# The last layer of a fused four-layer kernel on Trainium2: who adds the first group's residual, when the experts' shifts enter the sums, and what the experts are ranked by

## The chip, the cores and the metric

The kernel runs on the 8 cores of one Trainium2 chip. Each core computes one sequence of the batch (256 tokens of width 128) and shares nothing with the others. The metric is the device time of the slowest core in microseconds.

## What is computed

A stack of four layers in float32, each as x = x + layernorm(layer(layernorm(x))): a gated delta-rule attention, a small per-column network, a causal softmax attention with 16 heads, and a mixture of 8 experts. The change touches the last one only:

```python
def _L1_ffn_ref(hidden_states, Wg, We, be):          # 8 experts, TOP_K = 2
    x = hidden_states.reshape(T, H)
    probs = jax.nn.softmax(x @ Wg, axis=-1)
    top_vals, top_idx = jax.lax.top_k(probs, TOP_K)
    gates = top_vals / jnp.sum(top_vals, axis=-1, keepdims=True)
    expert_out = jnp.einsum('th,ehd->etd', x, We) + be[:, None, :]
    tok = jnp.arange(T)[:, None]
    sel = expert_out[top_idx, tok, :]
    out = jnp.sum(gates[..., None] * sel, axis=1)
    return out.reshape(B, S, H)
```

`be` is one shift vector per expert. The result of the layer is normalised and added to the residual stream.

## The kernel before

The 256 tokens are two groups of 128 (one token to a partition), group 0 and group 1. The order of the work on each engine is written out by hand: every engine has one list of calls (TensorE L755 to L813, ScalarE L1188 to L1259, VectorE L1612 to L1669), and semaphores join them. An engine works its list strictly in order, so a call whose input is late holds up everything behind it.

TensorE's products go to eight PSUM banks, which `Banks` hands out in turn (L49 to L94): `begin` (L329) takes the next bank and waits until its last reader is done.

For a group g the last layer goes like this, by the names in the code:

1. `attn_out(g)` (L709 to L723): a product of the bias row (one row deep, L717) and eight of the attention's output matrix (L722). VectorE takes the moments from PSUM (L112, L114), ScalarE makes the reciprocal root in two steps (L118, L120), VectorE adds to `x_res` (L1441), takes the moments again, and writes the normalised tokens `xn` (L125).
2. `moe_norm(g)`: TensorE turns `xn` (L340), ScalarE copies it out (L958). `moe_logits(g)`: the product with the gate matrix, 8 columns (L733). `moe_experts(g)`: two products of 512 columns, four experts each (L740), into two banks.
3. `moe_top(g)` on VectorE: row maximum (L1554) and difference to it (L1555). `moe_exp(g)`: ScalarE's exponential in place (L1181). `moe_ranks(g)`: three instructions compare each expert's probability with every other one (L1565, L1567, L1568), four more turn the ranks into gates (L1570 to L1573).
4. `moe_mix(g, i, ...)` on VectorE: eight instructions, one for each expert, weight the 128 columns of its product by its gate and sum them in two accumulators, even and odd experts (L1583, L1586).
5. The experts' shifts: TensorE turns the gates (`moe_gates`, L746), ScalarE copies them out (L1185), TensorE multiplies them with the 8 rows of `be` (`moe_shift`, L752), and `moe_out(g)` on VectorE adds that product to the sum (L1595), adds the two accumulators (L1598) and takes the moments (L112, L114).
6. `moe_add(g)` on VectorE: take the collected shift off `x_res` (L1605), normalise the sum (L125), add it (L1610). Then SyncE stores the group (L849), which has waited for that at L848.

Around the change the lists read, on VectorE: the moments and output of `attn1`, `moe_mix(0, 0, 0, 2)`, `norm_output(norm_m, 1)`, `moe_mix(0, 0, 2, 4)`, `moe_mix(0, 1, 4, 8)`, `moe_top(1)`, `moe_out(0)`, `moe_ranks(1)`, `moe_add(0)`, `moe_mix(1, ...)`, `moe_out(1)`, `moe_add(1)`; on TensorE: `attn_out(1)`, `moe_experts(0)`, `moe_gates(0)`, `moe_norm(1)`, `moe_shift(0)`, `moe_logits(1)`, `moe_experts(1)`, `moe_gates(1)`, `moe_shift(1)`. GpSimd's list ends long before that with a mask (L946). The step that `moe_gates` on TensorE waits for is a count of VectorE's steps:

```python
                def moe_gates(g):
                    ps = begin(f"gT{g}")
                    pe.wait_ge(gating, GATING * (g + 1))
                    nc.tensor.matmul(ps[0:EXPERTS, 0:PART], gates[g][:], ident[:], start=True, stop=True
                                     ).then_inc(banks.filled(f"gT{g}"), 1)
```

Of the kernel before, what the change touches and what calls it, by code (L numbers as in the profile page):

```python
# [131 lines left out]
def sandwich(nc, ins, out):  # L132
    with ExitStack() as ctx:
        def sb(name, shape):
            return ctx.enter_context(nc.sbuf_tensor(name, shape, F32))
# [35 lines left out]
        wg, be_rows = sb("wg", [PART, EXPERTS]), sb("be_rows", [EXPERTS, WIDTH])  # L171
# [60 lines left out]
        gatesT = [sb(f"gatesT{g}", [EXPERTS, PART]) for g in range(2)]  # L232
# [29 lines left out]
        stored = sem("stored")  # L262

        def half(h):
            return slice(h * BANK, (h + 1) * BANK)
# [53 lines left out]

        GATING = 8  # L320


        with nc.Block() as block:
            @block.tensor
            def _(pe):
# [417 lines left out]
                def moe_gates(g):  # L743
                    ps = begin(f"gT{g}")
                    pe.wait_ge(gating, GATING * (g + 1))
                    nc.tensor.matmul(ps[0:EXPERTS, 0:PART], gates[g][:], ident[:], start=True, stop=True  # L746
                                     ).then_inc(banks.filled(f"gT{g}"), 1)

                def moe_shift(g):
                    ps = begin(f"be{g}")  # L750
                    pe.wait_ge(*banks.used_at(f"gT{g}"))
                    nc.tensor.matmul(ps[:, 0:WIDTH], gatesT[g][:], be_rows[:], start=True, stop=True  # L752
                                     ).then_inc(banks.filled(f"be{g}"), 1)
# [51 lines left out]
                attn_out(1)  # L805
                moe_experts(0)
                moe_gates(0)
                moe_norm(1)
                moe_shift(0)
                moe_logits(1)  # L810
                moe_experts(1)
                moe_gates(1)
                moe_shift(1)  # L813

            @block.sync
            def _(sp):
# [15 lines left out]
                for dst, name in ((wg, "wg"), (be_rows, "be")):  # L832
                    sp.dma_start(dst[:], ins[name]).then_inc(in_moe, 16)
# [19 lines left out]
            def _(pool):  # L853
# [86 lines left out]
                for C in (1, 2):  # L940
# [6 lines left out]
                                        compare_op=ALU.is_ge, fill=MASKED, base=0, channel_multiplier=1).then_inc(bias_masked, 1)  # L947

            @block.scalar
            def _(act):  # L950
# [232 lines left out]
                def moe_gates(g):  # L1183
                    act.wait_ge(*banks.filled_at(f"gT{g}"))
                    nc.scalar.activation(gatesT[g][:], banks.tile(f"gT{g}")[0:EXPERTS, 0:PART], ACT.Copy  # L1185
                                         ).then_inc(banks.used(f"gT{g}"), 1)
# [67 lines left out]
                moe_gates(0)  # L1254
# [3 lines left out]
                moe_gates(1)  # L1258
# [3 lines left out]
            def _(dve):  # L1262
# [295 lines left out]
                def moe_probs(g):  # L1558
                    dve.wait_ge(m_exped, g + 1)

                def moe_ranks(g):
                    square = [PART, EXPERTS, EXPERTS]
                    mine, other = prob[g][:].unsqueeze(2).to_broadcast(square), prob[g][:].unsqueeze(1).to_broadcast(square)

                    step(nc.vector.tensor_tensor(above[g][:], other, mine, ALU.subtract))  # L1565
                    dve.wait_ge(made, 8)
                    step(nc.vector.tensor_tensor(above[g][:], above[g][:], before[:], ALU.is_gt))  # L1567
                    step(nc.vector.tensor_reduce(rank[g][:], above[g][:], AX_X, ALU.add))  # L1568

                    step(nc.vector.scalar_tensor_tensor(chosen[g][:], rank[g][:], float(TOP), prob[g][:], ALU.is_lt, ALU.mult))  # L1570
                    step(nc.vector.tensor_reduce(row_sum[g][:], chosen[g][:], AX_X, ALU.add))
                    step(nc.vector.reciprocal(row_sum[g][:], row_sum[g][:]))
                    step(nc.vector.tensor_scalar(gates[g][:], chosen[g][:], row_sum[g][:], None, ALU.mult))  # L1573
# [18 lines left out]
                def moe_out(g):  # L1592
                    total = mixed[g][0]
                    dve.wait_ge(*banks.filled_at(f"be{g}"))
                    nc.vector.tensor_tensor(total[:], total[:], banks.tile(f"be{g}")[:, 0:WIDTH], ALU.add  # L1595
                                            ).then_inc(banks.used(f"be{g}"), 1)
                    dve.wait_ge(*banks.used_at(f"be{g}"))
                    nc.vector.tensor_tensor(total[:], total[:], mixed[g][1][:], ALU.add).then_inc(delta_out, 1)  # L1598
                    dve.wait_ge(delta_out, 2 * g + 1)
                    norm_mo.run_moments(dve, g, total[:])  # L1600

                def moe_add(g):
                    total = mixed[g][0]
                    dve.wait_ge(shifted, shifts[0])
                    nc.vector.tensor_scalar(x_res[:, g, :], x_res[:, g, :], shift[g][:], None, ALU.subtract).then_inc(shifted, 1)  # L1605
                    shifts[0] += 1
                    dve.wait_ge(shifted, shifts[0])
                    norm_mo.run_output(dve, g, delta[g][:], total[:]).then_inc(delta_out, 1)
                    dve.wait_ge(delta_out, 2 * g + 2)
                    nc.vector.tensor_tensor(x_res[:, g, :], x_res[:, g, :], delta[g][:], ALU.add).then_inc(res_moe, 1)  # L1610
# [40 lines left out]
                moe_probs(0)  # L1651
                moe_ranks(0)
                normalise(1, 1)
# [18 lines left out]
def laid_out(np, a):  # L1672
# [11 lines left out]
    def column(w):  # L1684
# [22 lines left out]
        "wg": a["L1_ffn_Wg"], "we": a["L1_ffn_We"].transpose(1, 0, 2).reshape(WIDTH, -1), "be": a["L1_ffn_be"],  # L1707
# [27 lines left out]
```

## Time and profile before

| what | value |
|---|---|
| time, median of 3 runs | 171.07 us (170.45 to 171.35) |
| the profiled execution's own time | 170.9 us |
| span of its slowest core (core 4) | 169.0 us |
| spans of the eight cores | 166.6 to 169.0 us |
| mean granted TensorE clock of core 4 | 0.914 |
| busy, TensorE products | 129.2 us, 76% |
| busy, VectorE | 99.5 us, 59% |
| busy, ScalarE | 88.3 us, 52% |
| busy, GpSimd | 43.6 us, 26% |

The span runs from a core's first instruction to its last; the time of the execution is 1.9 us above the longest span. Busy shares are means over stages that are bound by different engines, so they say little on the last 18 us, which is all that the change touches; for these the chain of waits and the instructions in order of time are read. The clock of TensorE is granted at 1.00 or 0.50 of full speed, and a mean between these says for how much of the time it was low. A row of the timeline reads: start in us from the span's start, time in us, engine, source line, operation, output and inputs with shapes, how many; in brackets how long the engine had been idle, and what ended that.

### The profile page before, as it was taken

What the parts mean: (1) busy time and instruction counts of PE and PEld (TensorE: products, weight loads), DVE (VectorE), ACT (ScalarE), POOL (GpSimd) and SP (SyncE); (2) the same over time, 40 slices, a digit from 0 to 9 for tenths busy, and PEclk for the clock granted to TensorE, in tenths of its full rate; (3) what the DMA queues carried; (4) which work ended last, traced back from release to release, by engine and by line L of the source; (5) the groups of instructions that cost most, each with busy time, mean ns of one, the idle gap of its engine ahead of it and who ended that gap; (6) DMA issues with size and microseconds to landing.
All of it is one profiled execution on the core that took longest, in us unless ns stands there. A gap on an engine that the chain in (4) does not pass through costs nothing.

```text
span 169.0 us, 4313 instructions; the slowest of 8 cores (166.6 to 169.0 us)
## 1 busy us (share of the span) xinstructions
PE 129.2 (76%) x1714; PEld 97.3 (58%) x1714; DVE 99.5 (59%) x296; ACT 88.3 (52%) x267; POOL 43.6 (26%) x40
## 2 busy tenths in 40 slices
PE   0590693998699599999628968988998969996920
PEld 0470551532165599897617967957977858973300
DVE  3368698999999522447961151376355354616883
ACT  3345459996125764225652549189616968422201
POOL 7100549999940994600000000000000000000000
PEclk9999569999789879999995699999999999999585
DMA  4998999703700000000000000000000000000000
GB/s 91 218 289 298 296 299 304 250 6 121 255 0 0 8 4 4 0 4 4 0 0 4 0 0 2 4 2 0 4 0 0 0 4 2 0 0 0 4 16 16
DMA packets 5415, 10.59 MB, mean 63 GB/s; under 512 B 1098, under 2 KB 3732, under 8 KB 5268
## 3 DMA queue, kind: packets, MB, share of 16 engines
q1 hardware_dynamic: 5396, 10.32, 20.3%
q8 instruction: 14, 0.23, 0.6%
q14 instruction: 5, 0.04, 0.1%
HBM read 10.19 MB, written 0.13 MB: 61 GB/s over the span
## 4 chain that ended last, share of the span: by engine, by line
PE 46%; DVE 32%; ACT 12%; issue 6%; DMA 2%; DVEq 0%; ACTq 0%
PE psum L515 8%; PE psum L704 6%; DVE psum L1357 5%; DVE D L1353 5%; PE psum L427 4%; PE psum L656 4%; ACT yk_yq L1163 3%; DVE yk_yq L1289 3%; PE psum L639 2%; PE psum L722 2%; PE psum L534 2%; PE psum L627 2%; DVE mixed L1586 2%; DMA x_res<-in_x 2%; DVE yk_yq L1524 2%
## 5 line engine op out<-in xcount | busy, mean ns | idle before, releaser
L427 PE MATMUL psum<-M_tiles,xnT_pad 128*64 128x512 f32 x64 | 16.4, 640 | 5.3 <-POOL M_tiles L891 2.9
L1163 ACT ACTIVATE yk_yq<-yk_yq,least 128x128 f32<-128x128 f32 (+1 forms) x32 | 14.2, 445 | 4.6 <-DVEq L1530 4.5
L1524 DVE CUSTOM_DVE_ANT_0 yk_yq<-psum,BK 128x128 f32<-128x128 f32 (+1 forms) x32 | 10.2, 355 | 5.0 <-PE psum L680 2.7
L427 PEld LDWEIGHTS psum<-M_tiles,xnT_pad 128*64 128x64 f32 x64 | 4.3, 139 | 13.0 <-issue 9.5
L1357 DVE TENSOR_TENSOR psum<-psum,D 128x31 f32<-128x31 f32 (+15 forms) x31 | 10.8, 349 | 1.1
L704 PE MATMUL psum<-D,T_tiles 128*128 128x64 f32 x96 | 11.2, 274 | 0.0
L1353 DVE TENSOR_TENSOR D<-D,psum 128x31 f32<-128x31 f32 (+15 forms) x31 | 10.5, 338 | 1.1
L704 PEld LDWEIGHTS psum<-D,T_tiles 128*128 128x128 f32 x96 | 11.0, 192 | 0.0
L515 PE MATMUL psum<-V,D 64*64 64x64 f32 x256 | 9.6, 227 | 0.0
L958 ACT ACTIVATE M_tiles<-psum 128x512 f32<-128x512 f32 x7 | 4.0, 592 | 10.5 <-PE psum L534 6.8
L891 POOL TENSOR_TENSOR M_tiles<-M_tiles,wqkv 128x1024 f32<-128x1024 f32 x4 | 9.3, 2365 | 0.3 <-POOLq L885 0.3
L656 PE MATMUL psum<-xnT_pad,wqkv 128*128 128x128 f32 x64 | 8.2, 280 | 1.2 <-ACT xnT_pad L958 1.2
L515 PEld LDWEIGHTS psum<-V,D 64*64 64x64 f32 x256 | 8.7, 141 | 0.2
L691 PE MATMUL psum<-ident,yk_yq 128*128 128x128 f32 x48 | 7.0, 276 | 2.0 <-ACT yk_yq L1163 2.0
L656 PEld LDWEIGHTS psum<-xnT_pad,wqkv 128*128 128x128 f32 x64 | 7.5, 192 | 1.7 <-ACT xnT_pad L958 1.5
L392 PE MATMUL psum<-yk_yq 64*32 64x64 f32 x128 | 3.9, 311 | 5.7 <-ACT yk_yq L997 5.7
L680 PE MATMUL psum<-D 64*128 64x128 f32 x96 | 7.0, 285 | 1.1 <-DVE D L1505 1.1
L1172 ACT ACTIVATE T_tiles<-psum 128x256 f32<-128x256 f32 (+1 forms) x16 | 7.2, 477 | 0.5 <-PE psum L691 0.5
L680 PEld LDWEIGHTS psum<-D 64*128 64x128 f32 x96 | 5.8, 187 | 2.7 <-DVE D L1505 1.3
L1505 DVE COPY D<-psum 128x512 f32<-128x512 f32 x6 | 4.1, 690 | 5.6 <-PE psum L656 5.3
L691 PEld LDWEIGHTS psum<-ident,yk_yq 128*128 128x128 f32 x48 | 5.4, 143 | 3.3 <-issue 3.2
L1143 ACT ACTIVATE T_tiles<-psum,ffn_shift,ffn_cols 128x128 f32<-128x128 f32 x16 | 6.0, 463 | 2.4 <-PE psum L627 2.4
(225 smaller groups left out, 307.3 us busy)
## 6 DMA issues: line engine op xcount, KB each, us to landing
M_tiles<-in_v_taps SPq DMA_DIRECT2D x1, 2048.0 KB, 11.8
BK<-in_distance_rows SPq DMA_DIRECT2D x1, 2048.0 KB, 21.3
wqkv<-in_wv SPq DMA_DIRECT2D x1, 512.0 KB, 6.0
wz<-in_wz SPq DMA_DIRECT2D x1, 512.0 KB, 13.8
win_rep<-in_win_rep SPq DMA_DIRECT2D x1, 512.0 KB
w_out<-in_wout_rep SPq DMA_DIRECT2D x1, 512.0 KB
wout<-in_wout SPq DMA_DIRECT2D x1, 512.0 KB, 14.5
BK<-in_wp SPq DMA_DIRECT2D x1, 512.0 KB, 15.5
```

The source lines that it names most:

```text
L427: last = nc.tensor.matmul(banks.tile(f"v{C}")[side(s), :], xnT_pad[:, C * SP + tap:(C + 1) * SP + tap], by_half(wv_taps[:, tap, :], s), st ...
L515: last = nc.tensor.matmul(ps(s)[:, own(n, r)], weights(s, n, r), right[side(s), own(n, r)], start=first and (n, r) == OWN_ORDER[0], stop=l ...
L656: last = nc.tensor.matmul(ps[:, j * PART:(j + 1) * PART], w[:, c:c + PART], axT[g][:], start=True, stop=True)
L680: last = nc.tensor.matmul(banks.tile(f"s{g}{i}")[:, c:c + PART], qT[g][at, tile, :], kT[b][at, tile, :], start=True, stop=True)
L691: last = nc.tensor.transpose(ps[:, e * TOKENS + b * PART:e * TOKENS + (b + 1) * PART], probs[j % AHEAD][:, e, c], ident[:])
L704: last = nc.tensor.matmul(ps[:, head(n)], PT[:, m, b * PART:(b + 1) * PART], AV[b][:].rearrange("p j n -> p (j n)")[:, head(m)], start=(b ...
L891: nc.gpsimd.tensor_tensor(wv_taps[:, tap, :], wv_taps[:, tap, :], wqkv[:, 2 * KEYS:], ALU.mult).then_inc(v_scaled, 1)
L1163: last = nc.scalar.activation(piece, piece, ACT.Exp, scale=-1.0, bias=least[j % AHEAD][:, e:e + 1], accum_out=sums[g][:, pair(j).start + 2 ...
L1172: nc.scalar.activation(PT[:, pair(j), cols], banks.tile(f"P{g}{j}")[:] .rearrange("p (e n) -> p e n", e=2)[:, :, cols], ACT.Copy).then_inc ...
L1353: nc.vector.tensor_tensor(part, B_ch[:, r, r + 1:CH].unsqueeze(1).to_broadcast(size), T_ch[:, 0:r + 1, r].unsqueeze(2).to_broadcast(size), ...
L1357: nc.vector.tensor_tensor(below, below, part, ALU.subtract).then_inc(T_steps, 1)
L1524: last = nc.vector.tensor_tensor_reduce(probs[j % AHEAD][:, e, 0:cols], banks.tile(name)[:, e * TOKENS:e * TOKENS + cols], bias[:, pair(j) ...
```

## The change

- `x_res` of group 0 gets its last residual from GpSimd: three instructions at the end of GpSimd's list (take off the shift, normalise, add), with a semaphore `first_out` of their own, for which SyncE waits before it stores group 0. VectorE's `moe_add(0)` is gone.
- The experts' shifts are loaded as one row of 1024 numbers and put into the banks of the experts by two products each, one row deep and 512 columns wide (`moe_shifts`), ahead of the experts' products, which now add to what is there. The turning of the gates, its copy, the product with `be` and the addition of its result are gone.
- The ranks are taken from the differences to the row maximum (`lead`) and not from the exponentials, so the comparison doesn't wait for ScalarE. `moe_ranks(1)` stands ahead of `moe_out(0)`, the new `moe_gates(1)` behind it.

```diff
@@ TensorE @@
-                def moe_experts(g):
-                    pe.wait_ge(in_we, 16)
-                    for i in range(2):
-                        ps = begin(f"e{g}{i}")
-                        nc.tensor.matmul(ps[:], mxT[g][:], we[:, half(i)], start=True, stop=True
+                def moe_shifts(g):
+                    pe.wait_ge(in_moe, 32)
+                    for i in range(2):
+                        ps = begin(f"e{g}{i}")
+                        nc.tensor.matmul(ps[:], ones[:], be_row[:, half(i)], start=True, stop=False)
+
+                def moe_experts(g):
+                    pe.wait_ge(in_we, 16)
+                    for i in range(2):
+                        nc.tensor.matmul(banks.tile(f"e{g}{i}")[:], mxT[g][:], we[:, half(i)], start=False, stop=True
                                          ).then_inc(banks.filled(f"e{g}{i}"), 1)
...
                 attn_out(1)
+                moe_shifts(0)
                 moe_experts(0)
-                moe_gates(0)
+                moe_shifts(1)
                 moe_norm(1)
-                moe_shift(0)
                 moe_logits(1)
                 moe_experts(1)
-                moe_gates(1)
-                moe_shift(1)
@@ SyncE @@
-                for dst, name in ((wg, "wg"), (be_rows, "be")):
+                for dst, name in ((wg, "wg"), (be_row, "be")):
                     sp.dma_start(dst[:], ins[name]).then_inc(in_moe, 16)
...
                 for g in range(2):
-                    sp.wait_ge(res_moe, g + 1)
+                    sp.wait_ge(*((first_out, 3), (res_moe, 1))[g])
                     sp.dma_start(out[g * PART:(g + 1) * PART, :], x_res[:, g, :]).then_inc(stored, 16)
@@ GpSimd, at the end @@
+                pool.wait_ge(shifted, 5)
+                pool.wait_ge(m_normed, 1)
+                nc.gpsimd.tensor_scalar(x_res[:, 0, :], x_res[:, 0, :], shift[0][:], None, ALU.subtract).then_inc(first_out, 1)
+                pool.wait_ge(delta_out, 1)
+                pool.wait_ge(norm_mo.moments, 2)
+                pool.wait_ge(norm_mo.roots, 2)
+                nc.gpsimd.tensor_scalar(delta[0][:], mixed[0][0][:], norm_mo.mv[0][:, 0:1], norm_mo.rstd[0][:], ALU.subtract, ALU.mult
+                                        ).then_inc(first_out, 1)
+                pool.wait_ge(first_out, 2)
+                nc.gpsimd.tensor_tensor(x_res[:, 0, :], x_res[:, 0, :], delta[0][:], ALU.add).then_inc(first_out, 1)
@@ ScalarE @@
-                    nc.scalar.activation(prob[g][:], prob[g][:], ACT.Exp).then_inc(m_exped, 1)
+                    nc.scalar.activation(prob[g][:], lead[g][:], ACT.Exp).then_inc(m_exped, 1)
...
                 norm_m.run_root(act, 1)
-                moe_gates(0)
                 keep_norm("mT", 1)
                 moe_exp(1)
                 norm_mo.run_root(act, 0)
-                moe_gates(1)
                 norm_mo.run_root(act, 1)
@@ VectorE @@
-                    nc.vector.tensor_scalar(prob[g][:], logits, row_max[g][:], None, ALU.subtract
+                    nc.vector.tensor_scalar(lead[g][:], logits, row_max[g][:], None, ALU.subtract
                                             ).then_inc(banks.used(f"logits{g}"), 1)
...
-                    mine, other = prob[g][:].unsqueeze(2).to_broadcast(square), prob[g][:].unsqueeze(1).to_broadcast(square)
+                    mine, other = lead[g][:].unsqueeze(2).to_broadcast(square), lead[g][:].unsqueeze(1).to_broadcast(square)
+                    dve.wait_ge(*banks.used_at(f"logits{g}"))
...
+                def moe_gates(g):
+                    dve.wait_ge(m_exped, g + 1)
                     step(nc.vector.scalar_tensor_tensor(chosen[g][:], rank[g][:], float(TOP), prob[g][:], ALU.is_lt, ALU.mult))
...
                 def moe_out(g):
                     total = mixed[g][0]
-                    dve.wait_ge(*banks.filled_at(f"be{g}"))
-                    nc.vector.tensor_tensor(total[:], total[:], banks.tile(f"be{g}")[:, 0:WIDTH], ALU.add
-                                            ).then_inc(banks.used(f"be{g}"), 1)
-                    dve.wait_ge(*banks.used_at(f"be{g}"))
                     nc.vector.tensor_tensor(total[:], total[:], mixed[g][1][:], ALU.add).then_inc(delta_out, 1)
...
-                moe_probs(0)
                 moe_ranks(0)
+                moe_gates(0)
...
                 moe_mix(0, 1, 4, 8)
                 moe_top(1)
+                moe_ranks(1)
                 moe_out(0)
-                moe_probs(1)
-                moe_ranks(1)
-                moe_add(0)
+                moe_gates(1)
                 moe_mix(1, 0, 0, 4)
                 moe_mix(1, 1, 4, 8)
                 moe_out(1)
```

## Rows read from the trace of the kernel before

**Rows 1.** Spans and mean granted clocks of two of the eight cores.

```profile
core 0: 166.9 us, clock 0.919
core 4: 169.0 us, clock 0.914
```

**Rows 2.** Timeline, core 4: VectorE from group 1's first mixing to the end.

```profile
154.96 0.60 DVE L1583 TENSOR_SCALAR mixed<-psum,gates 128x128 f32<-128x128 f32 x2
155.61 0.35 DVE L125 TENSOR_SCALAR xn<-x_res,n_moe_mv,n_moe_rstd 128x128 f32<-128x128 f32 x1
...
157.96 0.17 DVE L1554 TENSOR_REDUCE row_max<-psum 128x1 f32<-128x8 f32 x1
158.16 0.23 DVE L1555 TENSOR_SCALAR prob<-psum,row_max 128x8 f32<-128x8 f32 x1
158.30 0.28 DVE L1595 TENSOR_TENSOR mixed<-mixed,psum 128x128 f32<-128x128 f32 x1
...
158.62 0.29 DVE L1598 TENSOR_TENSOR mixed<-mixed 128x128 f32<-128x128 f32 x1
...
159.27 0.18 DVE L114 BATCH_NORM_AGGREGATE n_moe_out_mv<-n_moe_out_stats 128x2 f32<-128x6 f32 x1
159.37 0.19 DVE L1565 TENSOR_TENSOR above<-prob 128x64 f32<-128x64 f32 x1
...
160.11 0.17 DVE L1570 SCALAR_TENSOR_TENSOR chosen<-rank,prob 128x8 f32<-128x8 f32 x1
...
160.71 0.23 DVE L1573 TENSOR_SCALAR gates<-chosen,row_sum 128x8 f32<-128x8 f32 x1
160.97 0.29 DVE L1605 TENSOR_SCALAR x_res<-x_res,shift 128x128 f32<-128x128 f32 x1
...
161.89 0.60 DVE L1583 TENSOR_SCALAR mixed<-psum,gates 128x128 f32<-128x128 f32 x2
...
164.50 0.29 DVE L1595 TENSOR_TENSOR mixed<-mixed,psum 128x128 f32<-128x128 f32 x1
164.82 0.29 DVE L1598 TENSOR_TENSOR mixed<-mixed 128x128 f32<-128x128 f32 x1
...
166.74 0.29 DVE L1610 TENSOR_TENSOR x_res<-x_res,delta 128x128 f32<-128x128 f32 x1
```

**Rows 3.** Timeline, core 4: TensorE over the same stretch.

```profile
150.24 0.48 PE L717 MATMUL psum<-bp_row,ones 1*128 1x128 f32 x2
...
150.65 2.05 PE L722 MATMUL psum<-BK,M_tiles 128*128 128x128 f32 x16
...
152.54 1.88 PE L740 MATMUL psum<-BK,xnT_pad 128*128 128x512 f32 x4
...
156.01 0.33 PE L340 MATMUL psum<-ident,xn 128*128 128x128 f32 x1 [1.28 <-DVE xn L125]
...
156.76 0.36 PE L733 MATMUL psum<-wg,xnT_pad 128*128 128x8 f32 x2
...
156.97 3.66 PE L740 MATMUL psum<-BK,xnT_pad 128*128 128x512 f32 x4
```

**Rows 4.** The experts' products, L740: ns of one record (least, median, most) and their starts.

```profile
L740 PE MATMUL psum<-BK,xnT_pad x8: 592/814/1122, 152.5 to 159.6; 128*128 128x512 f32 x8
```

**Rows 5.** Timeline, group 0's logits: from TensorE's product to VectorE.

```profile
143.99 0.36 PE L733 MATMUL psum<-wg,xnT_pad 128*128 128x8 f32 x2
...
144.38 0.17 DVE L1554 TENSOR_REDUCE row_max<-psum 128x1 f32<-128x8 f32 x1 [2.75 <-PE psum L733]
```

**Rows 6.** Windows, core 4: busy of PE, PEld, DVE, ACT, POOL; then granted clock, DMA.

```profile
154.00:156.00 2.00, 0.73 (x3) 0.10 (x2) 1.78 (x8) 0.65 (x3) 0.00 (x0) 1.00 0.00 0
157.00:160.00 3.00, 3.00 (x6) 1.04 (x5) 2.65 (x13) 0.69 (x3) 0.00 (x0) 0.51 0.03 5
```

**Rows 7.** Two lines' instructions: GpSimd's L937 and VectorE's L1372, ns and starts.

```profile
L937 POOL TENSOR_TENSOR D<-T_tiles,chunk_tiles x2: 1249/1770/2292, 55.0 to 58.5; 128x512 f32<-128x512 f32 x2
L1372 DVE SCALAR_TENSOR_TENSOR T_tiles<-chunk_tiles,of_chunk,T_tiles x1: 1283/1283/1283, 54.9 to 54.9; 128x1024 f32<-128x1024 f32 x1
```

More of the change, by code:

```diff
@@ L170, in sandwich @@
         bp_row = sb("bp_row", [1, WIDTH])
-        wg, be_rows = sb("wg", [PART, EXPERTS]), sb("be_rows", [EXPERTS, WIDTH])
+        wg, be_row = sb("wg", [PART, EXPERTS]), sb("be_row", [1, EXPERTS * WIDTH])
         minus_A = sb("minus_A", [PART, 2])
@@ L231, in sandwich @@
         above = [sb(f"above{g}", [PART, EXPERTS, EXPERTS]) for g in range(2)]
-        gatesT = [sb(f"gatesT{g}", [EXPERTS, PART]) for g in range(2)]
+        lead = [sb(f"lead{g}", [PART, EXPERTS]) for g in range(2)]
         mixed = [[sb(f"mixed{g}{i}", [PART, WIDTH]) for i in range(2)] for g in range(2)]
@@ L261, in sandwich @@
         m_normed, gating, m_exped, mixing = sem("m_normed"), sem("gating"), sem("m_exped"), sem("mixing")
-        stored = sem("stored")
+        first_out, stored = sem("first_group_out"), sem("stored")
         def half(h):
@@ L318, in pair @@
             return slice(first, first + 3, 2)
-        GATING = 8
         with nc.Block() as block:
@@ L738, in moe_experts @@
                     for i in range(2):
-                        ps = begin(f"e{g}{i}")
-                        nc.tensor.matmul(ps[:], mxT[g][:], we[:, half(i)], start=True, stop=True
+                        nc.tensor.matmul(banks.tile(f"e{g}{i}")[:], mxT[g][:], we[:, half(i)], start=False, stop=True
                                          ).then_inc(banks.filled(f"e{g}{i}"), 1)
[L743 to L753, printed above, removed]
                 tail_turn(1)
@@ L1180, in moe_exp @@
                     act.wait_ge(*banks.used_at(f"logits{g}"))
-                    nc.scalar.activation(prob[g][:], prob[g][:], ACT.Exp).then_inc(m_exped, 1)
[L1183 to L1186, printed above, removed]
+                    nc.scalar.activation(prob[g][:], lead[g][:], ACT.Exp).then_inc(m_exped, 1)
                 norm_delta.run_root(act, 0)
@@ L1554, in moe_top @@
                     step(nc.vector.tensor_reduce(row_max[g][:], logits, AX_X, ALU.max))
-                    nc.vector.tensor_scalar(prob[g][:], logits, row_max[g][:], None, ALU.subtract
+                    nc.vector.tensor_scalar(lead[g][:], logits, row_max[g][:], None, ALU.subtract
                                             ).then_inc(banks.used(f"logits{g}"), 1)
-                def moe_probs(g):
-                    dve.wait_ge(m_exped, g + 1)
                 def moe_ranks(g):
                     square = [PART, EXPERTS, EXPERTS]
-                    mine, other = prob[g][:].unsqueeze(2).to_broadcast(square), prob[g][:].unsqueeze(1).to_broadcast(square)
+                    mine, other = lead[g][:].unsqueeze(2).to_broadcast(square), lead[g][:].unsqueeze(1).to_broadcast(square)
+                    dve.wait_ge(*banks.used_at(f"logits{g}"))
                     step(nc.vector.tensor_tensor(above[g][:], other, mine, ALU.subtract))
@@ L1593, in moe_out @@
                     total = mixed[g][0]
-                    dve.wait_ge(*banks.filled_at(f"be{g}"))
-                    nc.vector.tensor_tensor(total[:], total[:], banks.tile(f"be{g}")[:, 0:WIDTH], ALU.add
-                                            ).then_inc(banks.used(f"be{g}"), 1)
-                    dve.wait_ge(*banks.used_at(f"be{g}"))
                     nc.vector.tensor_tensor(total[:], total[:], mixed[g][1][:], ALU.add).then_inc(delta_out, 1)
-                    dve.wait_ge(delta_out, 2 * g + 1)
+                    dve.wait_ge(delta_out, g + 1)
                     norm_mo.run_moments(dve, g, total[:])
@@ L1608, in moe_add @@
                     norm_mo.run_output(dve, g, delta[g][:], total[:]).then_inc(delta_out, 1)
-                    dve.wait_ge(delta_out, 2 * g + 2)
+                    dve.wait_ge(delta_out, 3)
                     nc.vector.tensor_tensor(x_res[:, g, :], x_res[:, g, :], delta[g][:], ALU.add).then_inc(res_moe, 1)
@@ L1706, in laid_out @@
         "bp": a["L1_attn_bp"][None], "distance_rows": np.tile(rows[:, None, :], (1, PART, 1)),
-        "wg": a["L1_ffn_Wg"], "we": a["L1_ffn_We"].transpose(1, 0, 2).reshape(WIDTH, -1), "be": a["L1_ffn_be"],
+        "wg": a["L1_ffn_Wg"], "we": a["L1_ffn_We"].transpose(1, 0, 2).reshape(WIDTH, -1), "be": a["L1_ffn_be"].reshape(1, -1),
     }
```

## Prediction, on record before the changed kernel was run

> **What bounds the kernel now.** I read first the spans: core 4 sets the time with 169.0 us, and core 0, with the same list of work, is done 2.1 us earlier [rows 1]. The change touches only the last 18 us, so next I read the chain of waits there, and then the instructions in order of time. From about 155 us on the chain lies on VectorE almost without a gap: from group 1's first mixing instruction at 154.96 to the last addition, which ends at 167.03, VectorE leaves no pause that another engine fills, except the one for the last normalisation's root [rows 2]. TensorE has all of group 0's experts' products done early, then waits 1.28 us for `xn` of group 1, and has room again after the second experts' products [rows 3]. So what counts is (a) how much work leaves VectorE's list behind 155 us and (b) whether anything that VectorE needs comes later than before.
>
> The sum is made against the profiled execution (170.9 us), which stands 0.17 us below the median of the runs (171.07 us). About 0.5% of the time, 0.86 us, is what a measurement of this kernel can tell from no change.
>
> **What leaves VectorE.** Three pieces, by the distances between starts [rows 2]. The addition of the shifts' product in group 0: 158.30 to 158.62, 0.32 us. `moe_add(0)`: from 160.97 to 161.89, 0.92 us. The same addition in group 1: 164.50 to 164.82, 0.32 us. Together 1.56 us, all on the path.
>
> **What comes back by order.** Before, L1595 could start 0.14 us after L1555, which it doesn't read. Now the first comparison reads what L1555 writes and must wait for its end: 0.25 us (0.23 and some 0.02 for the semaphore), so 0.11 more. Ranking by the differences instead of the exponentials takes a wait for ScalarE away, but before that wait was covered by `moe_out(0)`, which lay between: worth 0 by itself. In the new order the exponential has the three comparisons, the addition and the moments as its cover, some 1.5 us for an instruction of 0.2; without them that much would come back. In group 0 the ranks lie in a stretch where VectorE waits for the attention's products anyway: 0.
>
> **What TensorE is given.** The turning of the gates and the small product go; they ran in pauses, worth 0 on the path but for the VectorE additions counted above. New are two shift products ahead of each pair of experts' products, and both pairs stand ahead of the turning of group 1's `xn`. One experts' record takes 0.59 us at the least [rows 4], four in a row take 1.88 [rows 3], so (1.88 - 0.59) / 3 = 0.43 us from one to the next, two records a product: 0.86 us, at full clock. For a product of the same 512 columns but one row deep the trace has no row. The bounds: nothing, or an experts' product at half clock, (3.66 - 1.12) / 3 x 2 = 1.69 us [rows 3, 4]. The nearest rows say that a shallow product is not cheaper: the bias product, one row deep, holds TensorE for 0.41 us (150.24 to 150.65), where one of 128 rows with as many columns takes (152.54 - 150.65) / 8 = 0.24 [rows 3]. I take 0.86.
>
> **The new times.** The first shift product starts where `moe_experts(0)` did, 152.54. Two of them: 154.26. The first bank is complete at 154.26 + 0.43 + 0.59 = 155.28, so VectorE's first mixing moves from 154.96 to some 155.3, and `xn` of group 1 from 155.61 to some 155.95; it ends at 156.3. TensorE isn't ready for it: experts until 155.98, the second pair of shifts until 157.70. The turning starts at about 157.75 where it started at 156.01. That is the wait that the change makes: 1.4 us behind work that isn't needed yet. From the turning to the logits' product it is 0.75 us [rows 3], from there to the row maximum 0.39 [rows 5]: 158.89. VectorE, pushed back by 0.35, would be there at 158.31, so it now stands for 0.58 us. The maximum is 0.93 later than its 157.96.
>
> From the maximum to the mixing of group 1 it was 3.93 us (157.96 to 161.89). Now: 0.20 to the difference, 0.25 to the comparisons, 0.74 for them (159.37 to 160.11), 0.65 from L1598 to the second moment instruction, 0.10 to the next, 0.60 for choice and gates (160.11 to 160.71), 0.26 to the mixing: 2.80 us [rows 2]. The mixing starts at 161.69, 0.20 earlier. Its products are there: they follow the logits' product by 0.2, so from 158.7, and the second bank would be full at 162.6 even at half clock (158.7 + 3.66 + 0.2), while it is needed at 163.0. Mixing takes 2.61 (161.89 to 164.50), then L1598 follows at once: 164.30 instead of 164.82. All behind it is unchanged. **Sum: 1.56 - 0.11 = 1.45 us off VectorE's path, 0.93 given back by TensorE's queue: -0.52 us**, so 170.4 against the profiled 170.9, and 170.5 against the median.
>
> **GpSimd.** Its three instructions wait in a list where nothing stands behind them; behind SyncE's wait for them stands the store of group 1. L1598 of group 0 comes at 158.89 + 1.19 = 160.08, and from L1598 to the last addition it is 1.92 us on VectorE [rows 2], so some 162.0. One GpSimd instruction with four times the elements took 1.25 us, and 2.29 where it was held up [rows 7]; two of these and the hold-up end by 165.6 at the worst. Store 1 isn't due before 166.5. Covered: 0. The shifts' load is 4 KB as before, and needed only in this last stage: 0.
>
> **A rule against the change.** L937 took 2.29 us instead of 1.25 the one time that it started while VectorE's L1372, with two inputs from SBUF, was running from 54.9 to 56.2 [rows 7]: one of the two engines stood still for the other. Work put on GpSimd beside a busy VectorE may so come back as waits of VectorE. The Trainium skill, page "SBUF — State Buffer", section "SBUF: two separate sides", states that the two share a pair of ports by an exclusive lock, held for a whole instruction, against VectorE instructions with two SBUF inputs or in a two-port mode. By that rule the mixing instructions, which read PSUM and one SBUF tile, wouldn't be held; the case is a rival below.
>
> **Rivals.**
> - *The clock falls under the shift products* (slower). In core 4 the granted clock went from 1.00 to 0.51 at about 157, after TensorE had been busy for 0.73 of 2 us [rows 6]; before, nothing on the path noticed. In the new order the shifts and the turning are on it. Each product ahead of the turning at 1.2 GHz costs 0.83 more. Past one such product there is no gain (0.52 / 0.83 = 0.6), and if it falls with `moe_experts(0)`, four of them give +3.3 - 0.5: 173.9; with the second pair only, +1.1: 172.2. For it: shallow products may not hold the clock. Against: TensorE has no pause any more from 152.5 to 157.7, where it had one. The Trainium skill, "TensorE: Matmul & The Clock Gate", section "What's actually happening", has the clock throttled by default and released by activity, which speaks for full clock here.
> - *The queue costs nothing*: shift products that stream faster than the experts', or a turning that gets ahead. Then the whole 1.45 is gained: 169.6. Against it the 0.41 us of the bias product.
> - *GpSimd holds VectorE up*: two instructions, at most 1.25 us each, 0.31 by a quarter of the elements, against the mixing: +0.62, so 171.2; with the upper bound 173.
> - *It is decided elsewhere.* Cores with the same work differ by 2.1 us [rows 1], and the runs by 0.9. Either sign, up to 1 us.
>
> **How the numbers follow.** The forecast, 0.5 us less than 171.07, so 170.5: 0.58. Clock: 0.13. No queue cost: 0.12. GpSimd: 0.07. Elsewhere: 0.10. Faster by over 0.5% (below 170.2): all of the second rival, 0.04 of the last and 0.06 of the forecast's own spread: 0.22. Slower (above 171.9): 0.12 of the clock's case and 0.04 of the last: 0.16. Within: 0.62. The range reaches down to the second rival, 169.6, and up to 171.9, which leaves out most of the clock's case.
>
> **What would show it.** Right: L1595, L746, L752 and L1185 gone; group 1's turning 5.2 us behind the first product after L722; VectorE idle before the row maximum, some 0.6 us with the logits' product as releaser, and 0.3 before the first mixing; 2.8 us from the maximum to the next mixing; GpSimd done near 163. Wrong: a turning less than 4 us behind, a clock of 0.5 before 157, or mixing instructions longer than before.

## The result, and the profile after

The changed kernel is slower, where half a microsecond less was forecast: 171.82 us against 171.06 (medians of 20 runs each), ratio 1.0047, 95% interval 1.0026 to 1.0069. That is 0.8 us more, and 1.3 us from the forecast: the time lies inside the stated range, near its upper end of 171.9, but the change went the other way. In some executions the cores of one die run at a lower clock and the time is some per cent longer; ratios, means and tails here leave these out, and with them core 5 of e10's profile.

Two things are read apart, what happens inside the cores' spans and what the time of an execution has outside them.

First, the last stage. It is read best as the distance from `attn_out(1)`'s first product with the output matrix (L722, now L719) to the end of the last addition, called the tail from here on. It is nearly the same in all eight cores of an execution: 16.36 to 16.40 us before, 16.49 to 16.66 changed (medians 16.38 and 16.50). So the tail lost 0.12 us, where the sum had it win 0.52.

Timeline of the changed kernel, core 0 (the slowest), TensorE's, VectorE's and GpSimd's work in the tail (the turning is TensorE's product with `ident`, which transposes):

```profile
150.22 2.05 PE L719 MATMUL psum<-BK,M_tiles 128*128 128x128 f32 x16
152.20 1.98 PE L739 MATMUL psum<-be_row,ones 1*128 1x512 f32 x4
...
154.11 1.98 PE L744 MATMUL psum<-BK,xnT_pad 128*128 128x512 f32 x4
...
155.27 0.61 DVE L1578 TENSOR_SCALAR mixed<-psum,gates 128x128 f32<-128x128 f32 x2 [0.66 <-PE psum L744]
155.80 0.34 DVE L125 TENSOR_SCALAR xn<-x_res,n_moe_mv,n_moe_rstd 128x128 f32<-128x128 f32 x1
...
156.02 1.98 PE L739 MATMUL psum<-be_row,ones 1*128 1x512 f32 x4
...
157.93 0.33 PE L337 MATMUL psum<-ident,xn 128*128 128x128 f32 x1
...
158.89 3.56 PE L744 MATMUL psum<-BK,xnT_pad 128*128 128x512 f32 x4
159.07 0.17 DVE L1549 TENSOR_REDUCE row_max<-psum 128x1 f32<-128x8 f32 x1 [1.07 <-PE psum L730]
...
161.89 0.61 DVE L1578 TENSOR_SCALAR mixed<-psum,gates 128x128 f32<-128x128 f32 x2
161.91 0.79 POOL L946 TENSOR_SCALAR delta<-mixed,n_moe_out_mv,n_moe_out_rstd 128x128 f32<-128x128 f32 x1 [21.65 <-ACT n_moe_out_rstd L120]
...
162.78 0.45 POOL L949 TENSOR_TENSOR x_res<-x_res,delta 128x128 f32<-128x128 f32 x1
...
164.50 0.29 DVE L1589 TENSOR_TENSOR mixed<-mixed 128x128 f32<-128x128 f32 x1
...
166.42 0.29 DVE L1603 TENSOR_TENSOR x_res<-x_res,delta 128x128 f32<-128x128 f32 x1
```

Four things are to be seen. The turning of group 1's `xn` is the last of an unbroken row of TensorE work and starts 7.71 us into the tail, where it started 5.36 in [rows 3]. `xn` was ready at 156.14; it waits 1.8 us. VectorE stands still for 1.07 us before the row maximum, released by the logits' product (L730). From the maximum to group 1's mixing it is 2.82 us (3.93 in [rows 2]), so that part of the change did what it should. And the GpSimd instructions end at 163.23, long before group 1's last addition at 166.42, which its store waits for.

Second, the time outside the spans. The time of an execution minus its longest core's span was 2.0 us before (mean of 22 runs beside e1 to e4, 1.99, from 1.85 to 2.21); in the changed kernel it is 2.50 on the mean of 18 runs, and spread from 1.71 to 3.37. No term of the sum stood for this.

### The profile page after: what moved, and what is told of

It reads as the page before. It is cut to its first block, busy times and chain, and to the rows that moved or that the text cites. A ratio compares the mean times of both kernels' runs of the same rounds, so it can differ in the third digit from the quotient of the medians.

```text
span 168.0 us, 4307 instructions; the slowest of 8 cores (167.0 to 168.7 us)
## 1 busy us (share of the span) xinstructions
PE 131.0 (78%) x1714; PEld 98.2 (58%) x1714; DVE 98.0 (58%) x291; ACT 88.0 (52%) x265; POOL 45.5 (27%) x43
## 4 chain that ended last, share of the span: by engine, by line
PE 44%; DVE 34%; ACT 12%; issue 6%; DMA 2%; DVEq 0%; ACTq 0%
PE psum L512 8%; DVE psum L1352 7%; DVE D L1348 6%; PE psum L701 6%; PE psum L653 4%; ACT yk_yq L1165 3%; DVE yk_yq L1284 3%; PE psum L636 2%; PE psum L719 2%; PE psum L739 2%; PE psum L531 2%; PE psum L624 2%; DMA x_res<-in_x 2%; DVE yk_yq L1519 2%; PE psum L677 2%
## 5 line engine op out<-in xcount | busy, mean ns | idle before, releaser
L942 POOL TENSOR_SCALAR x_res<-x_res,shift 128x128 f32<-128x128 f32 x1 | 0.6, 608 | 67.9 <-DVE xn L125 67.9
L1041 ACT ACTIVATE T_tiles<-psum,tail 128x64 f32<-128x64 f32 x32 | 6.6, 426 | 1.5 <-PE psum L435 1.5
```

## The experiments

All tails below are medians over the cores of the profiled execution (seven in e10); "outside" is the mean over the runs of the time minus the longest span. The kernel before, run beside each group of experiments on the same chip, had 1.97 to 2.00 outside each time.

| kernel | ratio to before (95%) | tail | outside |
|---|---|---|---|
| before | 1 | 16.38 | 1.99 |
| changed | 1.0047 (1.0026, 1.0069) | 16.50 | 2.50 |
| e1 old shifts | 0.992 (0.9891, 0.995) | 15.59 | 1.77 |
| e2 second pair late | 1.0014 (0.999, 1.0039) | 16.12 | 2.35 |
| e3 128-row shifts | 0.9988 (0.9964, 1.0012) | 15.76 | 2.07 |
| e4 shifts alone | 1.0087 (1.0055, 1.012) | 17.27 | 2.68 |
| e5 residual alone | 0.9937 (0.9916, 0.9958) | 15.56 | 1.81 |
| e6 residual on VectorE | 1.0091 (1.0061, 1.0121) | 17.40 | 2.69 |
| e7 128-row, second late | 0.9944 (0.9926, 0.9963) | 15.17 | 2.15 |
| e8 e1 and row loaded | 0.9944 (0.9926, 0.9961) | 15.59 | 1.77 |
| e9 changed again | 1.0047 (1.0017, 1.0078) | 16.49 | 2.75 |
| e10 four waits, TensorE's end | 0.9981 (0.9964, 0.9999) | 16.49 | 1.77 |
| e11 two waits, ScalarE's end | 1.0049 (1.0026, 1.0071) | 16.49 | 2.58 |
| e12 e8 and a spare pair | 0.9907 (0.9874, 0.9941) | 15.59 | 1.79 |
| e13 e7 with four waits | 0.9926 (0.9898, 0.9953) | 15.17 | 1.74 |
| e14 waits at TensorE's start | 1.0058 (1.0026, 1.0091) | 16.50 | 2.50 |
| e15 before, four waits | 1.0012 (0.9983, 1.0041) | 16.36 | 1.99 |
| e16 more waits at the start | 1.0044 (1.0021, 1.0067) | 16.50 | 2.19 |
| e17 two waits, TensorE's end | 0.9991 (0.9969, 1.0013) | 16.49 | 1.80 |

### The parts taken singly: e1, e4, e5, e6

e1, the shifts done as before, the rest as changed:

```diff
-                moe_shifts(0)
                 moe_experts(0)
-                moe_shifts(1)
+                moe_gates(0)
                 moe_norm(1)
+                moe_shift(0)
                 moe_logits(1)
                 moe_experts(1)
+                moe_gates(1)
+                moe_shift(1)
```

> The changed kernel with the experts' shifts done as before (gates turned, small product, one more VectorE addition a group), GpSimd's residual and the ranking by scores kept. Tail = from the first product of attn_out's matrix to the end of the last addition: 16.38 us before, 16.49 changed. Theory 1, TensorE's queue (the two pairs of shift products push group 1's turning back and eat what VectorE gains): tail 16.38 - 0.92 + 0.11 = 15.6 us, so some 0.8 us faster than before, 0.995. Theory 2, the residual on GpSimd holds VectorE up or delays something: tail 16.4 or more, no gain, with longer VectorE instructions beside GpSimd's. Theory 3, the loss of 0.8 us lies outside the tail and comes with GpSimd's part: tail 15.6, but time as the changed kernel's.

Tail 15.59, ratio 0.992: theory 1. GpSimd costs VectorE nothing here. In this kernel the turning is back at 5.36 and VectorE doesn't wait for the row maximum.

e4 has the shifts alone (e6 without the ranking by scores as well):

> The kernel before with the shifts' part of the change alone (ranks from the exponentials, residual of group 0 on VectorE). Theory 1: tail 16.38 - 0.64 + 1.5 (turning 0.9 + 0.7 later, less VectorE's own lag) = 17.3 us, so 0.9 slower than before. Theory 2: tail 16.0 or less, and the kernel is not slower than before.

Tail 17.27, turning at 7.71: the shifts alone lose 0.89 us of tail, though they take two VectorE instructions away.

e5 has the residual on GpSimd alone:

> The kernel before with group 0's residual on GpSimd alone (ranks from the exponentials, shifts as before). If VectorE's list is what bounds the tail and GpSimd holds nothing up: tail 16.38 - 0.92 = 15.46 us, time some 0.9 us below before, 0.995. If GpSimd shares something with VectorE: more than 15.6, with longer mixing instructions.

Tail 15.56 instead of 15.46: 0.82 us gained, faster than before. This is the cheapest edit of the study. The missing 0.10 us stands in one VectorE instruction. Timeline of e5, core 4, GpSimd's normalisation and VectorE's gates:

```profile
159.94 0.79 POOL L956 TENSOR_SCALAR delta<-mixed,n_moe_out_mv,n_moe_out_rstd 128x128 f32<-128x128 f32 x1 [19.53 <-ACT n_moe_out_rstd L120]
...
160.43 0.33 DVE L1585 TENSOR_SCALAR gates<-chosen,row_sum 128x8 f32<-128x8 f32 x1
```

The gates took 0.33 us in all eight cores of e5, where GpSimd was at work, and 0.23 in all eight of the changed kernel and of e1, where GpSimd starts only with the mixing behind them. The port that the prediction's rival named was not tested for it.

e6 takes the residual back to VectorE (`moe_add(0)` ahead of `moe_mix(1, 0, 0, 4)`):

> The changed kernel with group 0's residual back on VectorE (shifts and ranks as changed). Theory 1: tail 16.50 + 0.92 = 17.4 us, and over the kernel with the shifts alone (17.27) +0.11. Time outside the longest span: if it is GpSimd's last instructions that lengthened it (2.5 us in the changed kernel, 2.0 before), 2.0 here; if it goes with the one-row load or products, about 2.6.

Tail 17.40, as worked out; outside 2.69, so GpSimd's instructions are not what lengthened it. Over e4 it is the ranking by scores, 0.13 us longer: no gain of its own.

### The queue of TensorE: e2, e3, e7

e2:

```diff
-                moe_shifts(1)
                 moe_norm(1)
                 moe_logits(1)
+                moe_shifts(1)
                 moe_experts(1)
```

> The changed kernel with the second pair of shift products moved behind group 1's logits. Theory 1: group 1's turning starts 1.6 us earlier, the row maximum no longer waits (VectorE idle before it from 1.07 to under 0.1 us), tail 16.49 - 0.9 = 15.6 us if the clock stays at 1.00 for these products; with the clock at 0.50 under them the first bank of group 1 comes some 1.5 us late and the tail is about 17. Theory 2: tail changes by less than 0.3.

Between the two cases of theory 1. The turning comes at 5.98 and VectorE no longer waits for the maximum, but in seven of eight cores it now waits for group 1's products. Timeline, core 1, VectorE:

```profile
161.84 0.61 DVE L1578 TENSOR_SCALAR mixed<-psum,gates 128x128 f32<-128x128 f32 x2 [0.39 <-PE psum L744]
```

That wait is 0.36 to 0.91 us in the seven; the eighth has none and a tail of 15.56. The experts' products behind the second pair ran with the clock at 0.50, 3.0 to 3.8 us for the pair.

e3 makes the shift products as deep as the experts':

```diff
-        be_row = sb("be_row", [1, EXPERTS * WIDTH])
+        be_row = sb("be_row", [PART, EXPERTS * WIDTH])
...
+                nc.gpsimd.memset(ones_deep[:], 1.0 / PART)
...
-                        nc.tensor.matmul(ps[:], ones[:], be_row[:, half(i)], start=True, stop=False)
+                        nc.tensor.matmul(ps[:], ones_deep[:], be_row[:, half(i)], start=True, stop=False)
```

> The changed kernel with shift products 128 rows deep: every row holds the shifts, the other operand is 1/128 throughout, the same sum. 0.5 MB more are loaded. Theory 1a, a change between stationary operands of one row and of 128 rows costs TensorE 0.1 us on each side (as around the bias product): each pair takes 1.72 instead of 1.91 us, turning 5.2 instead of 5.7 us behind the first shift product, tail 16.0. Theory 1b, it is the change to an accumulating pair or the wait ahead of it: 1.9 a pair as in the changed kernel, tail 16.5. On the clock: if one-row products don't hold it, group 1's experts' products take 1.9 us here (3.56 in the changed kernel's core 0); if it falls for another reason, 2.7 to 3.6 again.

Timeline of e3, core 3, TensorE:

```profile
150.19 2.05 PE L719 MATMUL psum<-BK,M_tiles 128*128 128x128 f32 x16
152.07 1.88 PE L740 MATMUL psum<-be_row,ones_deep 128*128 128x512 f32 x4
153.79 1.88 PE L745 MATMUL psum<-BK,xnT_pad 128*128 128x512 f32 x4
155.51 1.88 PE L740 MATMUL psum<-be_row,ones_deep 128*128 128x512 f32 x4
157.23 0.27 PE L337 MATMUL psum<-ident,xn 128*128 128x128 f32 x1
```

From start to start a pair takes 1.72 us here, exactly what the prediction took, against 1.91 in the changed kernel; with the step from L719 (1.88 against 1.98) the turning is at 7.04 instead of 7.71. Theory 1a, though the price is 0.19 us for each change between a one-row and a 128-row operand (0.09 ahead of the next product and 0.10 between its two records), and the two pairs make four such changes; the second half of the last one falls behind the turning's start. Tail 15.76. Windows of both kernels, core 0 (busy of PE, PEld, DVE, ACT, POOL; granted clock): the changed one first, then e3.

```profile
156.00:158.00 2.00, 2.00 (x6) 0.73 (x5) 1.78 (x7) 0.00 (x0) 0.00 (x0) 1.00 0.00 0
159.00:161.00 2.00, 2.00 (x4) 0.85 (x4) 1.69 (x8) 0.21 (x1) 0.00 (x0) 0.53 0.00 0
```

```profile
156.00:158.00 2.00, 1.59 (x7) 0.90 (x6) 1.13 (x6) 0.49 (x2) 0.00 (x0) 1.00 0.00 0
159.00:161.00 2.00, 0.00 (x0) 0.00 (x0) 1.74 (x9) 0.50 (x2) 1.14 (x2) 1.00 0.01 4
```

In the changed kernel TensorE was busy without a pause up to the end of the turning at 158.26, then idle for 0.41 us ahead of the logits, and its clock fell to the lower level, 1.2 GHz, just behind the start of group 1's experts (0.53 from 159 to 161); in e3, with the same 0.41 us of pause, it stayed at 2.4 GHz until all products were done. Group 1's experts' products took 2.7 to 3.6 us in all eight cores of the changed kernel and 1.96 in all eight of e3. In the kernel before it was one core of eight, the profiled one of [rows 3], that took 3.66; the others took 1.96. In the changed kernel nobody waited for them; in e2 VectorE did.

e7 is e3 with e2's move:

> The 128-row shift products (1/128 throughout the other operand) and the second pair behind group 1's logits. Theory 1 (queue, and the clock that one-row products don't hold): turning at 5.6 us after attn_out's first product, no wait before the row maximum (7.4), clock at 1.00 so that the products are there by 9.3, mixing at 10.2, tail 15.1 us, which would beat the kernel before by 1.3 us and the first experiment's by 0.5. Rival: the clock falls here too, the second mixing waits, tail 15.6 to 16.1.

Tail 15.17, in all eight cores within 0.02; the experts' products 1.88 in all, no wait at either place. The queue and the clock are thus the two things that the shift products did in the tail, and both are gone. But the ratio fell by 0.0056 only, where 1.2 us of tail are 0.007: outside was 2.15, not 2.0.

### The time outside the spans: e8 to e12

e8 is e1 with the shifts also loaded into one row:

> The first experiment's kernel (shifts as before) with the shifts loaded also into one row of 1024 numbers that nothing reads, 4 KB more. Tail 15.6 us either way. Time outside the longest span: it was 2.5 us, and spread from 1.7 to 3.4, in the changed kernel, 1.8 in the first experiment's, 2.0 before, all narrow. If the load into one row is behind it, 2.4 or more with a spread; if it is the one-row products or the order on TensorE, 1.8.

Outside 1.77, from 1.68 to 1.91: not the load.

What else separates the kernels with 2.0 or less from those with more? TensorE's list ended, before, with a wait for VectorE's gates and two small products; the changed list ends with the experts' products, is 4 instructions shorter, and waits for nobody behind the logits. e9 is the changed kernel once more, e10 and e11 lengthen a list by waits that are long satisfied:

```diff
                 moe_experts(1)
+                for _ in range(4):
+                    pe.wait_ge(made, 2)
```

> The changed kernel itself, once more, as the base for the two that follow. Tail 16.5 us; time outside the longest span 2.5 us on the mean, spread from 1.7 to over 3; 0.8 us slower than before.

> The changed kernel with four waits at the end of TensorE's list that are long satisfied, so that TensorE issues as many instructions as before (the changed list has 4 fewer). Tail 16.5. If the time outside the longest span goes with the length of TensorE's list: 2.0 or less and narrow, as before. If it goes with the products themselves or their order: 2.5 with a spread.

> The changed kernel with two satisfied waits at the end of ScalarE's list (which the change made 2 shorter). Tail 16.5. If the time outside the span goes with the length of ScalarE's list: 2.0 or less; if not, 2.5 with a spread.

e9 repeats the result, 1.0047, with 2.75 outside (1.91 to 3.45). e10: 0.9981, outside 1.77 (1.69 to 1.86 in eleven runs). Four waits that compute nothing make the kernel 0.9 us faster than e9. e11: 1.0049, 2.58. So it is TensorE's list, not ScalarE's.

e12 puts a pair of one-row products at the end of e8's list:

> The eighth kernel (shifts as before, the row loaded) with one pair of one-row products into unused banks at the end of TensorE's list, where nothing waits for them. Tail 15.6. If one-row products by themselves lengthen the time outside the span: 2.3 or more with a spread; if it is the list's length or the order, 1.8.

Outside 1.79, tail 15.59: one-row products do not do it by themselves, not even as the last thing in the list.

### Length or end of the list: e14 to e17, and both mended: e13

> The changed kernel with the extra satisfied waits at the start of TensorE's list, where it waits for its first input anyway. Tail 16.5. If what counts is how many instructions TensorE's list holds, and so when the last piece of it is loaded: time outside the longest span 1.8 us, narrow, and all eight cores load the last piece before 165 us. If what counts is what TensorE does at its end: 2.5 to 2.7 with a spread.

> The kernel before with four satisfied waits at the end of TensorE's list. Tail 16.4. Its list is as long as in the kernels with 1.8 us outside the longest span already, but it has 2.0. If the list's length alone sets this: 1.8 to 2.0, no change in time beyond 0.2 us; a gain of 0.8 us as in the changed kernel would speak against the length as the cause there.

> The changed kernel with more satisfied waits at the start of TensorE's list (thirteen in place of one), so that its list is longer than the tenth kernel's; in e14 the extra waits came to only 2 instructions. If the length of the list decides: time outside the longest span 1.8 us and narrow, the last load of TensorE's instructions inside the span in all cores. If it is what stands at the end: 2.5 to 2.75 with a spread.

> The changed kernel with two satisfied waits at the end of TensorE's list, fewer than the four that took the loss away, so that the list is about as long as in e14. If the length decides: 2.5 us outside the longest span with a spread. If it is what stands at the end: 1.8.

The edits are the loop of e10 with other counts and places: 5 and 13 waits in place of the first wait of the list (e14, e16), 2 at the end (e17), 4 at the end of the kernel before (e15). Recorded instructions on TensorE: 3538 changed, 3540 in e14, 3544 in e16, 3541 in e10, 3540 in e17. The crossed cases decide: e17 has e14's length, its waits last, and 1.80 outside (1.73 to 1.84) where e14 has 2.50; e16 has the longest list of these and still 2.19 (1.77 to 2.74), with no gain. What counts is that waits stand behind group 1's experts' products, not the length by itself. That the length has a smaller part is not excluded: e16 lies between, and its longest spans were 0.6 us above those of before in its call (0.5 in e14, none in e9). In e15 the waits gain nothing, which the loads below explain.

The profile shows what goes with it. One of the DMA queues that load instructions has 13 or 14 loads within the span. The queue's row for core 0 of the changed kernel, then for the slowest core of e17 and the slowest of e16 (queue, kind: packets, MB, share of the engines):

```profile
q8 instruction: 13, 0.21, 0.6%
```

```profile
q8 instruction: 14, 0.23, 0.6%
```

```profile
q8 instruction: 13, 0.21, 0.5%
```

The fourteenth load lies within the span in all eight cores of e10, e13, e15 and e17, in seven of e1, e5, e8 and e12, and in none to two cores of the changed kernel and of e2, e3, e4, e6, e7, e9, e11, e14 and e16. Outside is 1.7 to 1.8 us in the first two sets (2.0 in e15) and 2.07 to 2.75 in the last; the kernel before has it in four of eight, and 2.0. The Trainium skill, "Runtime: NRT & Kernel Launch", section "Instruction fetch mechanics", says that an engine's sequencer loads its instructions by a queue of its own in blocks of 16 KiB; the rows of this queue agree, with 0.23 MB for 14 loads.

The kept traces also hold the loads behind the span's end. The queue's row for core 1 of the changed kernel from 168 to 172 us, whose span ends at 168.0, then for core 4 of the kernel before from 169 to 172, whose span ends at 169.0:

```profile
q8 instruction: 1, 0.02, 1.5%
```

```profile
q14 instruction: 1, 0.01, 0.9%
```

The first is the fourteenth load of 16 KiB; it starts 2.24 us behind the core's last instruction and ends at 3.18. The second is one of 8 KiB from another queue (half of what that section has for a block), 1.80 to 2.22 us behind. Set beside the time of the same profiled execution, with the spans of all cores put at one start:

| kernel | outside | end of the last instruction load, behind the longest span |
|---|---|---|
| before | 1.90 | 2.22 |
| e15 | 1.92 | 2.21 |
| e4 | 1.97 | 2.27 |
| e16 | 2.12 | 2.40 |
| changed | 2.18 | 2.50 |
| e6 | 2.22 | 2.56 |
| e2 | 2.48 | 2.76 |
| e7 | 2.67 | 2.94 |
| e11 | 2.83 | 3.17 |
| e9 | 2.84 | 3.16 |
| e14 | 3.09 | 3.38 |
| e1, e3, e5, e8, e10, e12, e13, e17 | 1.72 to 1.82 | 1.57 or less, or no load |

In eleven kernels the last load's end is 0.27 to 0.34 us above the time outside, whatever that is; in the eight others, whose loads end earlier, the time outside stays at 1.7 to 1.8. So what lies outside the spans is set by the last instruction load, where one comes late enough. This also explains e15: its waits brought the fourteenth load inside in all eight cores (four before), but the load of 8 KiB is still behind the end, in all eight, and ends 2.21 us behind. That load is late in exactly the kernels that keep `moe_add(0)` on VectorE (before, e4, e6, e15); so GpSimd's residual takes 0.2 us off the time outside (1.99 to 1.77 and 1.81 in e1 and e5), and the shift products' part of the change put 0.7 back (1.77 in e1, 2.50 in the changed kernel). Why a load comes late in one core and not in the next, and how waits in the list bring it forward, stays open.

e13:

> The seventh kernel (128-row shift products, the second pair behind group 1's logits) with the four satisfied waits at the end of TensorE's list. Tail 15.2 us as there; time outside the longest span 1.8 us instead of 2.15. Together 1.4 us below before, 0.992, faster than before and than the changed kernel.

0.9926, tail 15.17, outside 1.74 (1.68 to 1.86): by its mean 1.39 us less than before, of which 1.21 in the tail and 0.26 outside. It is faster than both kernels, and so are e1, e5, e7, e8 and e12, whose intervals overlap with its own: with the old shifts and GpSimd's residual nearly the same is had with less.

## Why the prediction was wrong, step by step

- *What leaves VectorE: right.* 1.45 us were forecast off its list. Maximum to mixing took 2.82 (2.80 forecast), and e5, with the residual alone, gained 0.82 of the 0.92 expected. The ranking by scores was worth nothing by itself, as said; e6 over e4 has it at +0.13, the forecast's +0.11.
- *GpSimd: right in the bound, off in the size.* The instructions took 0.61, 0.79 and 0.45 us, not 0.31 by a quarter of the elements. The mixing instructions beside them were no longer than before (0.61, 0.60, 1.13 us), so the rival that has GpSimd hold the mixing up is out; in e5, where another instruction of VectorE met GpSimd's, 0.10 us was lost. By the lock rule of the Trainium skill, "SBUF — State Buffer", section "SBUF: two separate sides", the mixing wouldn't be held, and the trace agrees.
- *The price of a shift product: the step of the tail that failed.* "I take 0.86." A pair and the change to the next operand took 1.91 us, not 1.72, three times, and the first change 0.1: 0.67 us too little in all, less the 0.05 that the forecast put ahead of the turning. The turning was forecast 5.2 us behind the start of the first shift product and came 5.73 behind it; in the tail that is 7.71 against 157.75 - 150.65 = 7.10. With VectorE's 2.82 instead of 2.80 these 0.61 us are the whole miss of the tail, 16.49 against 15.86. The sign was in the rows: a one-row bias product held TensorE for 0.41 us, one of 128 rows for 0.24 [rows 3]. The 0.17 between them was used to say that shallow products aren't cheaper, and wasn't added to the sum. With it in, 5.16 + 3 x 0.17 = 5.7, the tail comes out at no change. e3, without the change of depth, lands where the sum pointed: 15.76 against 16.38 - 0.52 = 15.86.
- *The rival of the clock: its mechanism was right, its place wrong.* It fell behind the one-row products in all eight cores, but after the turning and the logits, where nobody waited. What was argued against it ("no pause any more") held up to 158.26, but didn't keep the clock up. The section "What's actually happening" of the Trainium skill's page "TensorE: Matmul & The Clock Gate" has activity release the clock; here the engine's busy rows alone did not tell which way it would go.
- *The time outside the spans: the other step that failed.* It was taken as it stood, 1.9 us, without a word. It is 0.5 us more in 18 runs and 0.8 in e9, beside 0.6 by which the tail missed the sum. What the runs showed in its place is a load of instructions that ends up to 3.5 us behind a core's last instruction (core 3 of the changed kernel). The trace of before has such loads too, of 16 KiB in four cores and of 8 KiB in all eight, but nothing in it would have priced the change. What could have been noted is that the change takes the last wait off TensorE's list. None of the signs that the prediction lists as "wrong" looks outside the spans, and none of them came.
- *The sum of the two*: 0.12 us of tail and 0.5 to 0.8 outside make 0.6 to 0.9 of the 0.8 us measured. The mean of the longest spans was 169.2 us in the changed kernel's 18 runs and 168.7 to 169.0 in the runs of before; in e9's own call both had 168.7, so the remainder isn't told from scatter.

## What to carry to other kernels

Work that is ready early belongs behind the work that another engine waits for, not ahead of it, even if it is called preparation: a free place in an engine's list is free only where nothing stands behind it. Where a row shows one shape dearer than its neighbour, the difference goes into the sum and isn't only a bound. Part the measured time into what the spans hold and what they don't, for both kernels: a gain or loss outside the spans has to be looked for at the ends of the lists and in the loads of instructions behind the last of them. Four idle waits at the end of one list were worth 0.9 us in the changed kernel and nothing in the kernel before, so they are a thing to try, not a rule.

## What the runs showed of the hardware

- A change between a one-row and a 128-row stationary operand cost about 0.19 us in float32, in either direction (from pair to pair of 512 columns 1.91 against 1.72 us). The Trainium skill, "TensorE: Matmul & The Clock Gate", section "Why this matters for your kernels", has a product of 32 rows take the time of one of 128; between like products the records agree (0.43 us from one to the next in both depths), but at the change from one depth to the other they differ, and the measurement decides.
- Behind one-row products the granted clock fell from 1.00 to 0.50, 8.3 to 9.9 us into the tail, in all 79 cores of the ten kernels that have them ahead of group 1's experts, although TensorE's record has no pause over 0.41 us there; with 128-row products in the same places (e3, e7, e13) it stayed at 1.00 until the products were done in all 24 (1.96 against 2.7 to 3.6 us for the same two products in e3 and the changed kernel).
- The time outside the spans followed the last load of instructions: in eleven kernels it was 0.27 to 0.34 us less than the distance from the longest span's end to that load's end, and 1.7 to 1.8 us where the load came earlier or not at all.
- Satisfied waits at the end of TensorE's list brought that load inside the spans in all cores and took 0.7 to 1.0 us off the changed kernel's time outside (2.50 and 2.75 to 1.80 and 1.77), 0.4 off e7's, and nothing off that of before. Why they bring it forward, stays open.
- GpSimd's one-input instruction with a scalar for each partition took 0.61 and 0.79 us for 128 x 128, longer than its two-input addition (0.45).
- Beside that GpSimd instruction a VectorE instruction of 128 x 8 with both inputs from SBUF took 0.33 us in all cores of e5, and 0.23 where GpSimd stood still (e1, changed kernel); mixing instructions, which read PSUM, took the same beside it.
